# Queries and keys of a local attention held by halves of four heads

## The chip, the core and the metric

The kernel runs on one core of a Trainium2 chip. The metric is the device time of one execution in microseconds (us). Before the change three runs gave 1087.46, 1092.1 and 1095.2 us: the median is 1092.1 us.

## What is computed

Two blocks in a row on x of shape (4, 512, 128). The first is a feed-forward block of two layers, each with a local attention (windows of 64 tokens, 8 heads of 64) and a gated MLP; the second is an attention that selects keys by an index score. The change touches the queries and keys of the first:

```python
h = shift_token(x)                         # half of the channels one token later
q, k, v = split(h @ wqkv, 3)               # 8 heads of 64 each
q = l2norm(q) * qs ; k = l2norm(k) * ksc   # over the 64 of a head
def rotate_half(x): x1, x2 = split(x, 2) ; return concat([-x2, x1])   # two halves of 32
q = q * cos * scale + rotate_half(q) * sin * scale
k = k * cos / scale + rotate_half(k) * sin / scale
sim = q k^T per window of 64 with the window before it, masked
o = softmax(sim) v ; x = x + o @ wo ; then the MLP
```

## The kernel before

**Tiling.** One pass handles one of the 4 batch elements (L = 512 tokens, four tiles of 128), and the passes follow each other. A pass is `project` (L282: both layers of the local attention and their MLPs, and, between their steps, the index scores of the second block with the search for the best of them), then `bridge` (L1180) and `attend` (L1442), which are the second block. Tokens are the free axis of the projections; channels of heads are the partitions.

**What sets the order.** `project` writes for each engine one list of calls by hand, and each engine works its list strictly in order. Between engines semaphores count finished steps (`parts_ready`, `sq_ready`, `ab_ready`, `normed` and others). PSUM is cut into bank pairs X and Y (two banks of 512 columns each, used in turn through `pair(n)`), Z (two banks), W and U (one each). Before an engine's first product into a bank, `Region.start` makes PE wait until the last reader of what the bank held is done.

**Queries and keys before.** They are made in eight pairs per layer: n = 0 to 7, even ones keys, odd ones queries, two heads (128 partitions) each. For one pair:
- `qk` on PE: two products of 128x512 into the two banks of X or Y, one with the plain weights (L413), one with weights whose halves are swapped and kept in the table "rot" (L414).
- `squares` on ACT (L749) reads the plain bank; `square_sums` on PE (L422) sums four pairs' squares over each head, as four products of 32 columns side by side; `clip` on DVE (L993) and `inverse_norms` on ACT turn the sums into 1/norm; `spread` on PE (L431) lays them over the partitions of two pairs in Z.
- `sine_part` (L978, reads the swapped bank) and `cosine_part` (L987, reads the plain bank) on DVE, each 128x512 with scale and table; `add_parts` on POOL (L671) adds the two; `normalise` on DVE (L999) multiplies by Z.

**After them.** `scores` on PE: for each of four tiles the masks (L448, two products of 512 columns) and 16 products of 64 rows by 128 columns (L455; the trace shows each of these, as each product of f32, as two instructions). `row_max` (L1004) on DVE, `exps` (L761) on ACT, `norm_probs` (L675) on POOL, `prob_T` (L465) and `weigh_values` (L475) on PE, `project_heads` (L489) on PE and `x_next` (L1045) on DVE lead on to the layer's end. `values` (L439) are the projections of v.

**What lies between in layer 1.** DVE works the index search (`next_best`, `keep_indices`) between the steps of queries and keys, PE the `index_scores`, ACT their `relus` (L727), POOL `sum_heads` (first row at L645: the relus times the index weights) and `rope_products`. DVE's `rope_softplus` (L1037) is a product of 128x1024 from PSUM. At the program's start `build` (L1936) loads tables and weights and DVE folds scales into some of them (L2064 to L2088). `spin` issues products whose results nobody reads.

Of the kernel before, what the change touches and what calls it, by code (L numbers as in the profile page):

```python
# [9 lines left out]
P = 128  # L10
TILES = L // P
WIN = 64
# [29 lines left out]
def layout():  # L42
# [13 lines left out]
    for name, width in (("dkv4", 128), ("dq", CQ), ("kr4", 128), ("kr4p", 128), ("idxq", IDX_HEADS * DH),  # L56
                        ("idxk2", 128), ("qr", 256), ("qrp", 256), ("qkv", LAYERS * 3 * INNER),
                        ("rot", LAYERS * 2 * INNER), ("wo", LAYERS * 4 * D), ("w1", LAYERS * 2 * HID),
# [10 lines left out]
def constants():  # L69
# [9 lines left out]
    put("half_ones", (p[:, None] // DH == np.arange(32)[None, :] // 16))  # L79
    put("pick", (p[:, None] % 32 == 16 * (p[None, :] // DH)))  # L80
# [12 lines left out]
    sg = np.where(np.arange(DH) < DH // 2, -1.0, 1.0)  # L93
    for name, f in (("cos_q", np.cos(fr) * sc * 8.0), ("sin_q", np.sin(fr) * sc * 8.0 * sg),
                    ("cos_k", np.cos(fr) / sc), ("sin_k", np.sin(fr) / sc * sg)):
        put(name, np.tile(f.T, (2, 1)))
# [44 lines left out]
class Region:  # L141
# [3 lines left out]
    def __init__(self, full):  # L145
        self.full, self.jobs, self.read = full, {}, None

    def start(self, pe, b, job, read, count):

        assert (b, job) not in self.jobs, (b, job)  # L150
        self.jobs[b, job] = len(self.jobs) + 1
        if self.read:
            pe.wait_ge(*self.read)
        self.read = read(b, count)
# [19 lines left out]
class Signals:  # L174
# [3 lines left out]
    def __init__(self, make):  # L178
# [20 lines left out]
        self.parts_ready = sem("parts_ready", 16)  # L199
        self.ab_ready = sem("ab_ready", 16)  # L200
        self.normed = sem("normed", 16)
# [80 lines left out]
def project(nc, b, k, scope):  # L282
# [15 lines left out]
    sq = sb("sq", [P, 4, L])  # L298
    nrm = sb("nrm", [P, 2, L])
    pa, pb = sb("pa", [P, 2, L]), sb("pb", [P, 2, L])  # L300
    qT, kN = sb("qT", [P, PAIRS, L]), sb("kN", [P, PAIRS, WIN + L])
# [23 lines left out]
    def slot_of(h):  # L325

        return PAIRS * (h % 2) + h // 2
# [5 lines left out]
    NQK = 2 * PAIRS  # L333
    SHIFTS = 2 * TILES - 1

    def part(n):

        return n // 2, n % 2

    def rotated(n):  # L340
        c, which = part(n)
        return kN[:, c, WIN:] if which == K else qT[:, c, :]

    with nc.Block() as block:
        @block.tensor
        def _(pe):
# [6 lines left out]
            spin(nc, k, k.Z[:, 1, :], 4)  # L353
# [49 lines left out]
            def qk(l, n):  # L403

                c, which = part(n)
                at = (1 - which) * INNER + c * P
                reg, r = pair(n)
                r.start(pe, b, f"qk{l}.{n}", a.parts_ready, NQK * l + n + 1)
# [16 lines left out]
            def spread(l, g, p):  # L425

                rZ.start(pe, b, f"rn{l}.{g}.{p}", a.normed, NQK * l + 4 * g + 2 * p + 2)
                pe.wait_ge(*a.rn_ready(b, 2 * l + g + 1))
                for e in range(2):
                    j = 2 * p + e  # L430
                    last = mm(k.Z[:, e, :], C("pick")[quarter(j), :], nrm[quarter(j), g, :], start=True, stop=True)  # L431
# [10 lines left out]
            def scores(l, i, cs):  # L442
                reg, r = pair(i)
                pe.wait_ge(*a.normed(b, NQK * l + 2 * cs[-1] + 2))
                if 0 in cs:
# [5 lines left out]
                for c in cs:  # L451
                    for w in range(NW_T):
                        t0 = i * P + w * WIN
                        for par in range(2):
                            last = mm(reg[64 * w:64 * w + 64, par, c * P:(c + 1) * P],  # L455
                                      qT[half(par), c, t0:t0 + WIN], kN[half(par), c, t0:t0 + SLOTS],
                                      start=False, stop=True, skip_group_check=True)
                if PAIRS - 1 in cs:
# [39 lines left out]
            def variance(l):  # L498
                rY.start(pe, b, f"var{l}", a.lnh_ready, l + 1)
                pe.wait_ge(*a.sqh_ready(b, l + 1))  # L500
                mm(k.Y[:, 0, :], C("mean_ones"), sq[:, 0, :], start=True, stop=True).then_inc(rY.full, 1)
# [18 lines left out]


            qk(0, 0)
            qk(0, 1)
            qk(0, 2)
            qk(0, 3)
            qk(0, 4)
            square_sums(0, 0)
            qk(0, 5)
            qk(0, 6)
            qk(0, 7)  # L530
            spread(0, 0, 0)
            square_sums(0, 1)
            spread(0, 0, 1)
            values(0, 0)
            spread(0, 1, 0)
            values(0, 1)
            spread(0, 1, 1)
            scores(0, 0, (0, 1))
            scores(0, 0, (2, 3))
            values(0, 2)  # L540
            scores(0, 1, (0, 1))
            scores(0, 1, (2, 3))
            values(0, 3)
            scores(0, 2, (0, 1))
            scores(0, 2, (2, 3))
            prob_T(0, 0)
            scores(0, 3, (0, 1))
            scores(0, 3, (2, 3))
# [22 lines left out]
            qk(1, 0)  # L571
            qk(1, 1)
            values(1, 0)
            qk(1, 2)
            qk(1, 3)
            qk(1, 4)
            square_sums(1, 0)
            qk(1, 5)
            values(1, 1)
            qk(1, 6)  # L580
            qk(1, 7)
            spread(1, 0, 0)
# [1610 lines left out]
```

## Time and profile before

| | |
|---|---|
| time, median of three runs | 1092.1 us |
| the profiled execution, its own time | 1092.35 us |
| its span in the trace | 1090.6 us |
| busy: PE, PEld, DVE, ACT, POOL | 81%, 50%, 58%, 50%, 25% |

PE is TensorE's products, PEld its weight loads, DVE VectorE, ACT ScalarE, POOL GpSimd, SP SyncE. A busy share counts the time in which an engine has some instruction under way; PE's products overlap, and their ends are modelled. A line such as L413 is line 413 of the kernel above. The four passes take 263 us each and look alike; the text follows the first one.

### The profile page before, as it was taken

The page shows a single profiled execution, that of the slowest core. Times are in us where ns is not written, and L with a number is a line of the kernel's source. Part 1 is how long each engine was busy: PE and PEld are TensorE (multiplying, and loading weights), DVE is VectorE, ACT ScalarE, POOL GpSimd, SP SyncE. Part 2 cuts the span into 40 slices and gives each one's busy share as a digit, 9 for nine tenths or more (in the row PEclk, how much of TensorE's full clock was granted, in tenths as well). Part 3 has the DMA queues.
Part 4 walks back from the last instruction along what each step waited for, and adds up shares of the span by engine and source line. Part 5 has one row for each costly group of instructions (what it writes and reads, how often), then busy time and mean ns, then how long its engine had stood idle before and what let it go on. Part 6 is the DMA issues. An engine that isn't in the chain of part 4 may idle for free. (4 is left out here: it accounts for less than half of the span.)

```text
span 1090.6 us, 32227 instructions
## 1 busy us (share of the span) xinstructions
PE 880.1 (81%) x13860; PEld 545.0 (50%) x13892; DVE 629.7 (58%) x1271; ACT 549.0 (50%) x1570; POOL 270.2 (25%) x192
## 2 busy tenths in 40 slices
PE   2788987698698997778778898869777889877886
PEld 1345354476436346367543534637653353644764
DVE  2552995683263597676326289667423539956732
ACT  1165465264536565535634656625453654652545
POOL 0231570021032264011113248101112306700210
PEclk9999999999899999999969999989988999998998
DMA  8010011430001000242001001132100100014300
GB/s 308 1 35 1 13 24 22 89 77 13 7 10 26 11 20 16 45 94 47 6 5 35 1 10 26 22 80 70 25 7 4 35 1 20 16 23 87 70 12 6
DMA packets 80157, 38.65 MB, mean 35 GB/s; under 512 B 70864, under 2 KB 74960, under 8 KB 79696
## 3 DMA queue, kind: packets, MB, share of 16 engines
q1 hardware_dynamic: 80016, 36.60, 13.9%
q8 instruction: 110, 1.80, 0.7%
q14 instruction: 31, 0.25, 0.1%
HBM read 25.97 MB, written 1.18 MB: 25 GB/s over the span
## 5 line engine op out<-in xcount | busy, mean ns | idle before, releaser
L1696 POOL TENSOR_TENSOR SC<-SC,jrec 128x1024 f32<-128x1024 f32 x24 | 46.2, 1946 | 384.5 <-DVE jrec L1845 384.5
L1496 PE MATMUL PS<-onehot,CX 128*32 128x256 bf16 x3840 | 119.4, 276 | 27.0 <-DVE onehot L1823 13.5
L1496 PEld LDWEIGHTS PS<-onehot,CX 128*32 128x32 bf16 x3840 | 100.0, 97 | 41.8 <-issue 36.3
L1823 DVE TENSOR_SCALAR onehot<-idxb,consts 128x1024 bf16<-128x1024 f16 x160 | 84.3, 581 | 22.0 <-DMA idxb<-idx_scratch 15.7
L761 ACT ACTIVATE S<-PS,nmax 128x128 f32<-128x128 f32 x256 | 90.0, 398 | 6.1 <-DVE nmax L1004 6.1
L675 POOL TENSOR_TENSOR S<-S,rrec 128x1024 f32<-128x1024 f32 x32 | 61.0, 1905 | 78.6 <-DVE rrec L1009 78.6
L749 ACT ACTIVATE sq<-PS 128x512 f32<-128x512 f32 x64 | 38.1, 595 | 82.7 <-PE PS L414 62.1
L671 POOL TENSOR_TENSOR kN<-pa,pb 128x512 f32<-128x512 f32 x32 | 40.7, 1271 | 154.5 <-DVE pa L987 154.5
L413 PE MATMUL PS<-hT,wts 128*128 128x512 f32 x128 | 71.9, 645 | 5.1 <-ACT hT L739 4.0
L1741 ACT ACTIVATE PT<-PS 128x512 f32<-128x512 f32 x64 | 36.0, 595 | 78.8 <-PE PS L1551 78.6
L1751 ACT ACTIVATE OT<-PS 32x64 f32<-32x64 f32 x256 | 55.0, 215 | 34.3 <-PE PS L1567 31.1
L1839 DVE TENSOR_REDUCE jmax<-PS 128x8 f32<-128x2048 f32 x16 | 36.6, 2290 | 53.3 <-PE PS L1527 53.3
L1717 ACT ACTIVATE KC<-PS 128x256 f32<-128x256 f32 x64 | 24.5, 398 | 84.3 <-PE PS L1496 84.2
L414 PE MATMUL PS<-hT,wts 128*128 128x512 f32 x128 | 66.0, 597 | 0.0
L978 DVE SCALAR_TENSOR_TENSOR pb<-PS,wts,consts 128x512 f32<-128x512 f32 x64 | 47.9, 749 | 25.8 <-PE PS L414 25.5
L761 ACT ACTIVATION_READ_ACCUMULATOR S<-PS,nmax 128x1 f32 x256 | 60.9, 238 | 0.0
L1725 ACT ACTIVATE SC<-PS,jbias 128x256 f32<-128x256 f32 x128 | 58.7, 491 | 0.1
L1004 DVE TENSOR_REDUCE nmax<-PS 128x8 f32<-128x1024 f32 x32 | 39.1, 1222 | 21.8 <-PE PS L455 21.2
L489 PE MATMUL PS<-oT,wts 128*128 128x128 f32 x256 | 35.3, 284 | 18.5 <-issue 11.4
L987 DVE SCALAR_TENSOR_TENSOR pa<-PS,wts,consts 128x512 f32<-128x512 f32 x64 | 48.0, 749 | 2.0
L1855 DVE TENSOR_TENSOR fT<-PS,gate 128x128 f32<-128x128 f32 x16 | 4.7, 292 | 76.1 <-PE PS L1577 76.1
L671 POOL TENSOR_TENSOR qT<-pa,pb 128x512 f32<-128x512 f32 x32 | 40.7, 1271 | 30.6 <-DVE pa L987 30.6
(228 smaller groups left out, 1889.0 us busy)
## 6 DMA issues: line engine op xcount, KB each, us to landing
idxb<-idx_scratch SPq DMA_DIRECT2D x64, 256.0 KB, 3.8
v<-v SPq DMA_DIRECT2D x56, 128.0 KB, 2.3
wts<-weights_dram SPq DMA_DIRECT2D x1, 2560.0 KB, 21.0
consts<-consts_dram SPq DMA_DIRECT2D x1, 2291.5 KB, 8.9
qs<-qa SPq DMA_DIRECT2D x32, 64.0 KB, 2.3
x_next<-x_dram SPq DMA_DIRECT2D x4, 256.0 KB, 5.3
out<-o_sb SPq DMA_DIRECT2D x16, 64.0 KB, 1.5
wts<-weights_dram SPq DMA_DIRECT2D x1, 682.0 KB, 11.4
```

What stands on the lines that cost most here:

```text
L413: mm(reg[:, 0, :], W("qkv", l * 3 * INNER + at, P), hT[:, WIN:], start=True, stop=True)
L414: mm(reg[:, 1, :], W("rot", l * 2 * INNER + at, P), hT[:, WIN:], start=True, stop=True).then_inc(r.full, 1)
L671: nc.gpsimd.tensor_tensor(rotated(n), pa[:, n % 2, :], pb[:, n % 2, :], ALU.add).then_inc(a.ab_ready.sem, 1)
L675: nc.gpsimd.tensor_tensor(S[:, i, :, :], S[:, i, :, :], rrec[:, i, :].unsqueeze(2).broadcast_to([P, HEADS, SLOTS]), ALU.mult).then_inc(a.p ...
L761: last = op(S[:, i, h, :], reg[:, h // 4, (h % 4) * P:(h % 4 + 1) * P], ACT.Exp, bias=nmax[:, i, h:h + 1], accum_out=rsum[:, i, h:h + 1])
L978: link(ve.scalar_tensor_tensor(pb[:, n % 2, :], reg[:, 1, :], W("qks", 4 * l + 2 * (1 - which) + 1, 1), C(sin), ALU.mult, ALU.mult))
L987: ve.scalar_tensor_tensor(pa[:, n % 2, :], reg[:, 0, :], W("qks", 4 * l + 2 * (1 - which), 1), C(cos), ALU.mult, ALU.mult).then_inc(a.part ...
L1496: last = mm(bank[quarter(q), kind * 256:(kind + 1) * 256].rearrange("p (n t) -> p n t", t=16), k.CX[:, j, part, kind * 32:(kind + 1) * 32] ...
L1696: nc.gpsimd.tensor_tensor(part, part, scale.unsqueeze(2).broadcast_to([P, 4, COLS]), ALU.mult).then_inc(a.jnormed.sem, 1)
L1725: last = op(SC[:, i % 2, q, w, :], S4[:, q, w, :], ACT.Exp, bias=bias[:, i % 2, q, w:w + 1], scale=SCALE, accum_out=rsum[:, i % 2, q, w:w ...
L1751: last = op(out[:, q, :, :, :], heads[:, j::4, :, :], ACT.Copy)
L1823: last = ve.tensor_scalar(onehot[:, n % 2, j, :], k.idxb[:, n % 2, :], C("iota")[:, j:j + 1], None, ALU.is_equal)
```

## The change

The eight heads are laid out as two groups of four, for keys and queries four groups per layer instead of eight pairs (n = 0 to 3). A group fills both banks of X or Y: the low 32 channels of its four heads in one, the high 32 in the other, as four strips of 32 partitions each. Now rotating needs no swapped weights: low = low·cos − high·sin, high = high·cos + low·sin. So "rot" is not loaded (2560 KB become 1536 KB). PE makes a group with eight products of 32 weight columns; DVE takes each bank once, times cos and sin at once (128x1024, `high_parts` and `low_parts`); POOL subtracts and adds (two instructions); ACT still takes eight squares per layer, the one of the high half only after DVE has read that bank; square sums take two rounds that accumulate; `normalise` is 128x1024. A score is now the sum of two products of 32 rows, 32 in place of 16 per tile (64 instructions in place of 32), in two halves, and before its second half PE waits for its own first half (`strips_done`). The scale factors by halves are laid out once, by eight short copies on DVE at the start. The lists keep their order otherwise, with a group where two pairs stood.

```diff
             def qk(l, n):
-                mm(reg[:, 0, :], W("qkv", l * 3 * INNER + at, P), hT[:, WIN:], start=True, stop=True)
-                mm(reg[:, 1, :], W("rot", l * 2 * INNER + at, P), hT[:, WIN:],
-                   start=True, stop=True).then_inc(r.full, 1)
+                for e in range(2):
+                    for j in range(4):
+                        last = mm(reg[quarter(j), e, :], W("qkv", at + j * DH + 32 * e, 32), hT[:, WIN:],
+                                  start=True, stop=True, skip_group_check=True)
+                last.then_inc(r.full, 1)
...
             def square_sums(l, g):
-                pe.wait_ge(*a.sq_ready(b, NQK * l + 4 * g + 4))
-                for j in range(4):
-                    last = mm(k.Wb[quarter(j), :], C("half_ones"), sq[:, j, :], start=True, stop=True)
+                pe.wait_ge(*a.sq_ready(b, 2 * (NQK * l + 2 * g + 2)))
+                for e in range(2):
+                    for u in range(2):
+                        last = mm(k.Wb[quarter(2 * g + u), :], C("half_ones"), sq[:, u, e, :], start=(e == 0), stop=(e == 1),
...
-            def scores(l, i, cs):
+            def scores(l, i, m):
...
+                    pe.wait_ge(*a.normed(b, NQK * (l + 1)))
+                else:
+                    pe.wait_ge(*a.strips_done(b, TILES * l + i + 1))
+                for c in range(2):
+                    for e in range(2):
+                        for w in range(NW_T):
+                            t0 = i * P + w * WIN
+                            for par in range(2):
+                                strip = quarter(2 * m + par)
+                                last = mm(reg[64 * w:64 * w + 64, par, (2 * c + m) * P:(2 * c + m + 1) * P],
+                                          qT[strip, c, e, t0:t0 + WIN], kN[strip, c, e, t0:t0 + SLOTS],
+                                          start=False, stop=(e == 1), skip_group_check=True)
+                if m == 0:
+                    last.then_inc(a.strips_done.sem, 1)
...
             def add_parts(l, n):
+                pool.wait_ge(*a.turned_high(b, NQK * l + n + 1))
                 pool.wait_ge(*a.parts_ready(b, NQK * l + n + 1))
-                nc.gpsimd.tensor_tensor(rotated(n), pa[:, n % 2, :], pb[:, n % 2, :], ALU.add).then_inc(a.ab_ready.sem, 1)
+                turned, made = rotated(n), parts[:, n % 2, :, :, :]
+                nc.gpsimd.tensor_tensor(turned[:, 0, :], made[:, 0, 0, :], made[:, 1, 1, :], ALU.subtract).then_inc(a.ab_ready.sem, 1)
+                nc.gpsimd.tensor_tensor(turned[:, 1, :], made[:, 1, 0, :], made[:, 0, 1, :], ALU.add).then_inc(a.ab_ready.sem, 1)
...
+            def squares(l, n, e):
                 reg, r = pair(n)
-                act.wait_ge(r.full, r.nth(b, f"qk{l}.{n}"))
-                if n >= 4:
+                if e == 0:
+                    act.wait_ge(r.full, r.nth(b, f"qk{l}.{n}"))
+                else:
+                    act.wait_ge(*a.turned_high(b, NQK * l + n + 1))
...
+            def turned(l, n, e):
                 reg, r = pair(n)
...
+                return ve.scalar_tensor_tensor(parts[:, n % 2, e, :, :], reg[:, e, :].unsqueeze(1).broadcast_to([P, 2, L]),
+                                               k.qk_scale[:, 2 * l + 1 - which, e:e + 1], k.trig("kq"[which]),
+                                               ALU.mult, ALU.mult)
```

DVE's list of layer 0 and of layer 1, as it stands now:

```diff
+            high_parts(0, 0)
+            low_parts(0, 0)
+            high_parts(0, 1)
+            low_parts(0, 1)
+            high_parts(0, 2)
             clip(0, 0)
+            low_parts(0, 2)
+            high_parts(0, 3)
             normalise(0, 0)
+            clip(0, 1)
             normalise(0, 1)
+            low_parts(0, 3)
             normalise(0, 2)
             normalise(0, 3)
...
+            high_parts(1, 0)
+            low_parts(1, 0)
             rope_softplus()
+            high_parts(1, 1)
+            low_parts(1, 1)
+            high_parts(1, 2)
             next_best(0, 1)
             clip(1, 0)
+            low_parts(1, 2)
             next_best(0, 2)
+            high_parts(1, 3)
             next_best(0, 3)
             normalise(1, 0)
+            clip(1, 1)
+            low_parts(1, 3)
             normalise(1, 1)
+            keep_indices(0)
             normalise(1, 2)
             next_best(1, 0)
             normalise(1, 3)
```

Three places show what moved. The first is PE at the projections of layer 0, where `hT` is the input, `sq` the squares, `PS` the PSUM banks; before, around the first square sums (behind the fifth pair):

```order
L413 MATMUL PS<-hT,wts 128x512 [waits heads_loaded,parts_ready]
L414 MATMUL PS<-hT,wts 128x512
L422 MATMUL PS<-sq,consts 32x512 [waits sq_ready]
L422 MATMUL PS<-sq,consts 32x512 x3
L413 MATMUL PS<-hT,wts 128x512 [waits heads_loaded,parts_ready]
L414 MATMUL PS<-hT,wts 128x512
```

And now, from the first group on:

```order
L415 MATMUL PS<-hT,wts 32x512 [waits heads_loaded,hT_hi_ready,hT_lo_ready]
L415 MATMUL PS<-hT,wts 32x512 x7
L415 MATMUL PS<-hT,wts 32x512 [waits heads_loaded]
L415 MATMUL PS<-hT,wts 32x512 x7
L425 MATMUL PS<-sq,consts 32x512 [waits sq_ready]
L425 MATMUL PS<-sq,consts 32x512 x3
L415 MATMUL PS<-hT,wts 32x512 [waits heads_loaded,sq_ready,parts_ready]
L415 MATMUL PS<-hT,wts 32x512 x7
```

The square sums, which stood behind one pair more than they sum, now stand directly behind the two groups that they sum, and the third group behind them.

The second place is PE at the scores of one tile of layer 0, the masks first; `normed` counts DVE's normalisations. Before:

```order
L448 MATMUL PS<-consts 128x512 [waits parts_ready,normed]
L448 MATMUL PS<-consts 128x512
L455 MATMUL PS<-kN,qT 64x128 x8
L455 MATMUL PS<-kN,qT 64x128 [waits normed]
L455 MATMUL PS<-kN,qT 64x128 x7
L439 MATMUL PS<-wts,hT 128x512 [waits v_ready]
```

And now:

```order
L451 MATMUL PS<-consts 128x512 [waits sq_ready,parts_ready]
L451 MATMUL PS<-consts 128x512
L463 MATMUL PS<-kN,qT 64x128 [waits normed]
L463 MATMUL PS<-kN,qT 64x128 x15
L463 MATMUL PS<-kN,qT 64x128 [waits strips_done]
L463 MATMUL PS<-kN,qT 64x128 x15
L443 MATMUL PS<-wts,hT 128x512 [waits v_ready]
```

The products have doubled, the wait for the normalised groups stands ahead of all of them, and a wait for PE's own first half stands in the middle.

The third place is POOL in layer 1, at the last additions of queries and keys (`parts` are DVE's products, `relu` the index scores, `kb` a later key). Before:

```order
L671 TENSOR_TENSOR kN<-pa,pb 128x512 [waits parts_ready]
L645 TENSOR_TENSOR relu<-relu,wts 128x4x192 [waits relu_ready]
L648 TENSOR_TENSOR relu<-relu 128x2x192 [waits pool_sum]
L651 TENSOR_TENSOR score<-relu 128x192 [waits pool_sum]
L653 TENSOR_TENSOR score<-score,consts 128x128 [waits pool_sum]
L671 TENSOR_TENSOR qT<-pa,pb 128x512 [waits parts_ready]
L666 TENSOR_TENSOR kb<-pT 128x512 [waits pool_prod,ab_ready]
```

And now:

```order
L672 TENSOR_TENSOR kN<-parts 128x512 [waits parts_ready,turned_high]
L673 TENSOR_TENSOR kN<-parts 128x512
L644 TENSOR_TENSOR relu<-relu,wts 128x4x192 [waits relu_ready]
L647 TENSOR_TENSOR relu<-relu 128x2x192 [waits pool_sum]
L650 TENSOR_TENSOR score<-relu 128x192 [waits pool_sum]
L652 TENSOR_TENSOR score<-score,consts 128x128 [waits pool_sum]
L672 TENSOR_TENSOR qT<-parts 128x512 [waits parts_ready,turned_high]
L673 TENSOR_TENSOR qT<-parts 128x512
L665 TENSOR_TENSOR kb<-pT 128x512 [waits pool_prod,ab_ready]
```

Behind the index sums stood one addition of one pair's; now two stand there, a quarter of the layer's queries and keys.

## Rows read from the trace of the kernel before

**Rows 1.** The page's first part: busy time, share of the span, instructions.

```profile
PE 880.1 (81%) x13860; PEld 545.0 (50%) x13892; DVE 629.7 (58%) x1271; ACT 549.0 (50%) x1570; POOL 270.2 (25%) x192
```

**Rows 2.** Stretch, length; PE, PEld, DVE, ACT, POOL busy; clock, DMA share, GB/s.

```profile
40.70:68.90 28.20, 26.59 (x104) 9.37 (x103) 18.29 (x26) 8.39 (x14) 10.74 (x9) 1.00 0.09 19
108.90:139.50 30.60, 28.34 (x127) 11.10 (x128) 27.92 (x65) 13.68 (x22) 18.52 (x15) 1.00 0.08 18
139.50:173.40 33.90, 27.95 (x333) 20.17 (x334) 30.02 (x72) 20.32 (x78) 18.34 (x12) 0.95 0.07 14
```

**Rows 3.** Waits of DVE from 139 to 173: total, count, mean.

```profile
DVE x_next L1045 <- PE PS L489: 0.9, 1, 0.9
```

**Rows 4.** Part 5 of the page: count, busy and mean ns, idle before and releaser.

```profile
L978 DVE SCALAR_TENSOR_TENSOR pb<-PS,wts,consts 128x512 f32<-128x512 f32 x64 | 47.9, 749 | 25.8 <-PE PS L414 25.5
```

**Rows 5.** Timeline of layer 0: start, duration, engine, instruction, [idle before, releaser].

```profile
44.19 0.60 ACT L749 ACTIVATE sq<-PS 128x512 f32<-128x512 f32 x1 [3.79 <-PE PS L414]
44.19 0.75 DVE L978 SCALAR_TENSOR_TENSOR pb<-PS,wts,consts 128x512 f32<-128x512 f32 x1 [3.53 <-PE PS L414]
...
45.81 1.28 POOL L671 TENSOR_TENSOR kN<-pa,pb 128x512 f32<-128x512 f32 x1 [7.06 <-DVE pa L987]
...
51.31 1.07 PE L422 MATMUL PS<-sq,consts 128*32 128x512 f32 x8
...
52.31 1.13 PE L413 MATMUL PS<-hT,wts 128*128 128x512 f32 x2
...
54.13 1.02 PE L413 MATMUL PS<-hT,wts 128*128 128x512 f32 x2
...
59.11 0.69 DVE L999 TENSOR_TENSOR kN<-kN,PS 128x512 f32<-128x512 f32 x1 [0.41 <-PE PS L431]
...
68.94 1.23 DVE L1004 TENSOR_REDUCE nmax<-PS 128x8 f32<-128x1024 f32 x1 [0.79 <-PE PS L455]
```

**Rows 6.** The same view: scores of one tile, weight loads and products.

```profile
74.02 0.86 PEld L455 LDWEIGHTS PS<-kN,qT 64*64 64x64 f32 x32 [0.42 <-issue]
...
74.02 1.10 PE L455 MATMUL PS<-kN,qT 64*64 64x128 f32 x32
```

**Rows 7.** The same view: layer 1.

```profile
108.97 1.10 PE L413 MATMUL PS<-hT,wts 128*128 128x512 f32 x2 [1.00 <-ACT hT L739]
...
111.58 0.75 DVE L978 SCALAR_TENSOR_TENSOR pb<-PS,wts,consts 128x512 f32<-128x512 f32 x1
...
114.48 1.22 DVE L1037 SCALAR_TENSOR_TENSOR soft_kr<-PS,soft_kr 128x1024 f32<-128x1024 f32 x1
...
131.74 1.48 POOL L645 TENSOR_TENSOR relu<-relu,wts 128x768 f32<-128x768 f32 x1 [3.15 <-ACT relu L727]
...
135.51 1.26 POOL L671 TENSOR_TENSOR qT<-pa,pb 128x512 f32<-128x512 f32 x1
...
139.55 1.23 DVE L1004 TENSOR_REDUCE nmax<-PS 128x8 f32<-128x1024 f32 x1
```

**Rows 8.** The same view: DVE in the setup.

```profile
21.60 0.16 DVE L2064 TENSOR_TENSOR sig<-sig 128x1 f32<-128x1 f32 x1
...
31.78 0.57 DVE L2080 TENSOR_SCALAR wts<-wts 128x682 f32<-128x682 f32 x1 [2.86 <-PE PS L2024]
```

**Rows 9.** Stretches as in rows 2: standstills of PE and what followed.

```profile
184.20:186.50 2.30, 0.00 (x0) 0.00 (x0) 0.74 (x2) 2.29 (x4) 0.00 (x0) 1.00 0.00 0
187.00:190.50 3.50, 2.92 (x4) 0.67 (x2) 2.27 (x3) 0.69 (x1) 0.00 (x0) 0.51 0.01 2
415.80:418.30 2.50, 0.00 (x0) 0.00 (x0) 2.33 (x8) 2.10 (x9) 1.58 (x2) 1.00 0.00 0
419.50:422.50 3.00, 2.97 (x37) 2.68 (x37) 2.90 (x9) 2.84 (x16) 1.97 (x1) 0.50 0.00 0
156.00:158.00 2.00, 0.00 (x0) 0.00 (x0) 1.86 (x6) 1.65 (x6) 1.19 (x2) 1.00 0.00 0
158.00:162.00 4.00, 2.80 (x45) 2.60 (x46) 3.90 (x10) 2.81 (x16) 1.96 (x1) 1.00 0.01 4
```

More of the change, by code:

```diff
@@ L145, in __init__, with start @@
     def __init__(self, full):
-        self.full, self.jobs, self.read = full, {}, None
-    def start(self, pe, b, job, read, count):
+        self.full, self.jobs, self.read = full, {}, []
+    def start(self, pe, b, job, read, count, also=None):
         assert (b, job) not in self.jobs, (b, job)
         self.jobs[b, job] = len(self.jobs) + 1
-        if self.read:
-            pe.wait_ge(*self.read)
-        self.read = read(b, count)
+        for done in self.read:
+            pe.wait_ge(*done)
+        self.read = [read(b, count)] + ([also] if also else [])
     def more(self, b, job):
@@ L297, in project @@
     hT = sb("hT", [P, WIN + L])
[L298 to L301, printed above, removed]
+    sq = sb("sq", [P, 2, 2, L])
+    nrm = sb("nrm", [P, L])
+    parts = sb("parts", [P, 2, 2, 2, L])
+    qT, kN = sb("qT", [P, 2, 2, L]), sb("kN", [P, 2, 2, WIN + L])
     v = sb("v", [P, NW_T, TILES, INNER])
@@ L332, in project, with group @@
     K, Q = 0, 1
-    NQK = 2 * PAIRS
+    NQK = 4
     SHIFTS = 2 * TILES - 1
-    def part(n):
+    def group(n):
         return n // 2, n % 2
     def rotated(n):
-        c, which = part(n)
-        return kN[:, c, WIN:] if which == K else qT[:, c, :]
+        c, which = group(n)
+        return kN[:, c, :, WIN:] if which == K else qT[:, c, :, :]
     with nc.Block() as block:
@@ L403, in qk @@
             def qk(l, n):
-                c, which = part(n)
-                at = (1 - which) * INNER + c * P
+                c, which = group(n)
+                at = l * 3 * INNER + (1 - which) * INNER + c * 2 * P
                 reg, r = pair(n)
-                r.start(pe, b, f"qk{l}.{n}", a.parts_ready, NQK * l + n + 1)
+                r.start(pe, b, f"qk{l}.{n}", a.parts_ready, NQK * l + n + 1, a.sq_ready(b, 2 * (NQK * l + n + 1)))
                 if n == 0:
@@ L450, in scores @@
                            start=True, stop=False, skip_group_check=True)
[L451 to L458, printed above, removed]
+                    pe.wait_ge(*a.normed(b, NQK * (l + 1)))
[10 more added lines that the diff above has]
+                                          start=False, stop=(e == 1), skip_group_check=True)
+                if m == 0:
+                    last.then_inc(a.strips_done.sem, 1)
+                else:
                     last.then_inc(r.full, 1)
@@ L500, in variance @@
                 pe.wait_ge(*a.sqh_ready(b, l + 1))
-                mm(k.Y[:, 0, :], C("mean_ones"), sq[:, 0, :], start=True, stop=True).then_inc(rY.full, 1)
+                mm(k.Y[:, 0, :], C("mean_ones"), sq[:, 0, 0, :], start=True, stop=True).then_inc(rY.full, 1)
             def up(l, j):
@@ L816, in square_centred @@
                 act.wait_ge(rX.full, rX.nth(b, f"centred{l}"))
-                op(sq[:, 0, :], k.X[:, 0, :], ACT.Square).then_inc(a.sqh_ready.sem, 1)
+                op(sq[:, 0, 0, :], k.X[:, 0, :], ACT.Square).then_inc(a.sqh_ready.sem, 1)
             def log_variance(l):
@@ L2053, in _ @@
                     link(nc.vector.memset(xnT[:, 0:WIN], 0.0))
+                    scales = W("qks").rearrange("p (n e) -> p n e", e=2)
+                    for j in range(4):
+                        rows = slice(32 * j, 32 * j + 32)
+                        for e in range(2):
+                            link(nc.vector.tensor_copy(qk_scale[rows, :, e], scales[rows, :, (e + j) % 2]))
                     link(nc.vector.memset(kc4[:, 0:WIN], 0.0))
```

242 lines of the change are left out of this document (90 added, 152 removed).

## The prediction

> **What bounds the kernel now.** I read the page's shares first, then the stages, then the instructions of the stages that the change touches. No engine is full over the span: PE 81%, DVE 58%, ACT 50% [rows 1]. So I cut the first of the four passes over the batch, which are alike, into its stages. The projections of layer 0 (40.7 to 68.9) have PE at 26.6 of 28.2 us and DVE at 18.3; those of layer 1 (108.9 to 139.5) have DVE at 27.9 of 30.6, and the rest of that stage DVE at 30.0 of 33.9 [rows 2]. PE's records overlap, so its high share there means little; in layer 1 DVE is the bound: from 139 to 173 us it waited 0.9 us for PE before its last step, and hardly anywhere else [rows 3]. Whatever DVE loses before that, the pass loses. Elsewhere the first product on each pair waits for PE, 25.8 us over 64 of them [rows 4], and the scores of layer 0 then feed ACT.
>
> **What the change does to the work.** Times are of the profiled execution: span 1090.6, 1092.35 us in all, 0.25 above the median of 1092.1.
>
> PE, projections. Four strips of 32 columns side by side are what the square sums already do: four start at 51.31 and the next product at 52.31, so a set of four takes 1.00 us; a pair of full-width products takes 54.13 − 52.31 = 1.82 [rows 5]. A set in front of another needs its issue alone, 0.86 (the scores of a tile put as many columns through each of four parts of the array [rows 6]), so a group of two sets takes 1.86. Eight pairs become four groups: 14.6 us become 7.4 per layer. Square sums become two rounds, 1.86 for 1.00; the spreads halve.
>
> PE, scores. Thirty-two passes now take 0.86 us of issue and 1.10 with their tail [rows 6]. After the change there are twice as many, in two halves, and the second half waits for the end of the first: 1.10 + 0.05 + 1.10 = 2.25, so 1.15 more per tile.
>
> DVE. Sixteen products of 0.75 (128x512) [rows 4] become eight of 128x1024. No row shows these exactly; 1024 columns from PSUM with a constant factor take 1.22 [rows 7], two old ones 1.50. I take 1.28, 0.75 plus the 0.53 that the second 512 columns add between 0.69 [rows 5] and 1.22. The ends move the stage by 0.5 us down or 1.8 up per layer. Eight multiplications of 0.69 that follow each other closely become four of 1.22. DVE saves some 2.1 us per layer. ACT keeps its eight squares of 0.60, POOL its eight additions of 1.27 [rows 5], now two to a group.
>
> Setup. The eight linked copies (some 0.16 us each, as a short step beside them, 1.3 in all) lie before DVE's wait of 2.86 us for PE [rows 8] and cost nothing; without that wait they cost 1.3 once. The dropped part of the weights' load could matter once, at the program's first projection; I take 0.
>
> **The walk through layer 0.** What decides is order. Group 0 is ready at 44.19 as a pair was before [rows 5] (the first one runs on a cold clock), group 1 at 45.9, a group later with the clock up. PE's next row is now the square sums. They need the square of group 1's high half, and that square waits until DVE has read the bank: three products from 44.19, 48.05, then 0.60 on ACT, 48.7. PE stands still from 45.9 to 48.7. Queued behind the wait is group 2, and DVE waits for it: square sums to 50.6, group 2 ready at 52.4, DVE idle from 49.4. Then: high part to 53.7, clip 54.4, low part 55.7, high part 57.0, normalise to 58.3; the second square sums (their square ends 57.7) are ready at 59.6; clip 60.3, normalise 61.5, last low part 62.8. Only now can POOL add the last group, 2.54 us, to 65.4; the last normalisation ends at 66.7, and the first tile's two halves at 68.95. Before, the reduction behind that tile began at 68.94. All that was saved has gone into 3.0, 1.3 and 1.4 us of waiting. Later tiles carry their 1.15 us; ACT's exponentials hide the first two, then PE's queue reaches the transposes late and about **1.0 us** stays.
>
> **The walk through layer 1.** Between DVE's products lie its searches, so the same wait is longer. PE begins at 108.97 and has group 0, a value product of 0.86 and group 1 behind it by 113.55. DVE's first product is at 111.58 [rows 7]; three products and the 1.22 step last to 116.7, the square to 117.4: PE idle for 3.8 us, group 2 ready at 121.2, DVE idle from 118.0 (3.2 us; the search behind that product can't pass it). Second square sums: 0.75 us of DVE idle at 129.6. The last low part ends at 132.3; the index scores in that bank, their relu, and then POOL's weighted sums stand ahead of the last group's additions: POOL begins the sums at 133.5 (131.74 before [rows 7]), needs 3.8 us as before (to the addition at 135.51), and adds from 137.3 to 139.9 where one addition was enough. DVE's last normalisation waits 1.05, ends 141.2, the two halves of scores cost a wait of 1.0, and the second tile's another 1.05. Idle 7.1, saved 2.1: **5.0 us**, and nothing behind has slack [rows 3]. The first reduction comes near 143.5 instead of 139.55 [rows 7].
>
> **The clock.** PE stood still from 184.2 to 186.5 and the granted clock is 0.51 from 187.0 to 190.5, the lower level of 1.2 GHz; after the standstill of 415.8 to 418.3 it is 0.50. After that of 156 to 158 it stays at 1.00 [rows 9]. The new standstills are 2.8 us (layer 0, before square sums), 3.8 (layer 1, the same) and 3.1 (layer 1, index scores to scores at 138 to 141), all longer than the ones that a fall followed. Behind each lies work on the path: square sums and group 2, or the first tile's scores. Some 3.5 us at half speed lose 1.75; I take 1.6 + 1.75 + 1.75 = **5.1 us** per pass. Bounds: 0, and 7 if the scores of layer 0 are caught too.
>
> Sum per pass: 1.0 + 5.0 + 5.1 = 11.1; four passes 44; 1092.35 + 44 = **1136 us**.
>
> **A rule against the change.** By the rows a group costs PE 1.86 and DVE 2 × 1.28 = 2.6, so halved projections alone can't pay. The Trainium skill says as much in TensorEngine Tiling (Array Packing), section Performance Considerations: packing speeds up TensorE but not the emptying of PSUM, which may become the bottleneck. By that rule alone the stage would go at DVE's pace: that is rival 2, and it comes out faster, not slower, since DVE's work shrinks too.
>
> **The rivals.**
> 1. The waits are as walked, but the clock stays at 2.4 GHz: 4 × 6.0 = 24, **1116 us**. For it: the idle of 156 to 158 without a fall. Against: the two longer ones.
> 2. DVE's work, not PE's order, sets the stages: high part of group 2 directly behind low part of group 1. Layer 0 would then be bounded by POOL's last additions, scores near 64.3 instead of 68.9 (−4.6, +1.0 for tiles), layer 1 by DVE's 2.1 less: −5.7 per pass, **1070 us**. It decides if group 2 is ready within 0.1 us of that low part's end. Against: the square sums stand ahead of it in PE's row and their square needs DVE.
> 3. Layer 0 gains these 3.6 and layer 1 loses 5.0: +1.4 per pass, **1098 us**, no change. It needs layer 0's wait to be much shorter than 3 us.
> 4. The strips don't run side by side and a group takes 8 × 0.86 = 6.9 us: 5 more for each of 32 groups less some slack, about **1230 us**. Against: the four at 51.31 [rows 5].
>
> **Chances.** Forecast 0.52 (its own range 1122 to 1152), rival 1 0.22, rival 2 0.12, rival 3 0.10, rival 4 and anything worse 0.04. One per cent (11 us) is about what a measurement of this kernel can tell from no change. Faster is rival 2, 0.12; same is rival 3, 0.10; slower the rest, 0.78. The range from 1095 to 1156 leaves out rival 2, rival 4 and the edge of rival 3.
>
> **What would show it.** In the new profile: square sums of a layer starting about 4.5 us after group 0 is ready with PE empty before them; DVE's third high part 3 us late in both layers; the last two additions of POOL in layer 1 behind its weighted sums; the first reduction at about the old distance from the first projection in layer 0, 4 us or more later in layer 1; a group of projections at 1.9 us; a tile's scores at 2.25; granted clock 0.5 behind the standstills. The prediction is wrong if DVE goes from low part 1 to high part 2 without waiting, if the new products take 1.5 us, or if the clock holds.

## The result, and the profile after

The changed kernel takes 1177.8 us (median of four runs, 1170.0 to 1188.5) against 1091.2: ratio 1.080, interval 1.0745 to 1.0854. That is 86 us slower. The forecast was slower, but 1136 us, and 1178 lies above its range. The page's first part after, to be held beside [rows 1]:

```profile
span 1168.2 us, 34479 instructions
...
PE 909.3 (78%) x15108; PEld 568.3 (49%) x15108; DVE 611.6 (52%) x1183; ACT 550.0 (47%) x1570; POOL 268.6 (23%) x192
```

DVE does 18 us less work than before (the forecast's 2.1 per layer make 17), and the span is 78 us longer: nothing was added to an engine that would account for it, so it is waiting or slowness. The same view as [rows 2], over the first pass after: two stages of layer 0 (projections to the first reduction, then the tiles), the same two of layer 1, and then two standstills of PE, each with what followed it:

```profile
39.44:70.74 31.30, 23.02 (x160) 8.17 (x159) 15.89 (x15) 8.26 (x14) 10.51 (x9) 0.83 0.08 18
70.74:113.33 42.59, 38.70 (x434) 23.91 (x435) 13.19 (x20) 28.14 (x86) 7.59 (x4) 0.97 0.05 11
113.33:150.75 37.42, 26.05 (x183) 9.67 (x184) 26.13 (x54) 13.27 (x22) 21.00 (x17) 0.88 0.07 15
150.75:188.81 38.06, 34.21 (x423) 24.67 (x424) 29.03 (x71) 20.68 (x78) 15.66 (x10) 0.80 0.06 13
118.20:121.50 3.30, 0.00 (x0) 0.01 (x1) 3.30 (x4) 1.24 (x3) 2.93 (x3) 0.99 0.36 79
121.80:125.00 3.20, 3.20 (x16) 0.75 (x16) 0.14 (x1) 0.00 (x0) 3.20 (x3) 0.52 0.02 5
143.40:146.50 3.10, 0.04 (x1) 0.00 (x0) 1.84 (x5) 0.19 (x1) 3.02 (x3) 0.81 0.29 63
146.50:162.00 15.50, 15.27 (x138) 8.24 (x138) 7.70 (x21) 6.65 (x34) 7.10 (x6) 0.50 0.09 19
```

And the tiles of layer 1 in the first pass before, for which [rows 2] has a longer stretch:

```profile
139.55:171.49 31.94, 26.23 (x326) 19.54 (x327) 29.31 (x70) 20.32 (x78) 18.29 (x12) 0.95 0.07 14
```

The granted clock stands in the third column from the end (1.00 is 2.4 GHz, 0.50 is 1.2 GHz). Before, it was 0.95 to 1.00 in all these stages. After, it is 0.80 to 0.97; behind the standstill of 118.2 to 121.5 it is 0.52 for 3.2 us, and behind that of 143.4 to 146.5 it is 0.50 for 15.5 us, in which PE was busy for 15.27. Over the whole execution the mean clock fell from 0.952 to 0.906: time at 1.2 GHz rose from (1 − 0.952) / 0.5 × 1090.6 = 105 us to 220.

The waits of the walk are there. Timeline after, layer 0, then layer 1:

```profile
45.80 2.28 PE L425 MATMUL PS<-sq,consts 128*32 128x512 f32 x6 [2.71 <-ACT sq L746]
...
51.21 1.28 DVE L972 SCALAR_TENSOR_TENSOR parts<-PS,qk_scale,consts 128x1024 f32<-128x1024 f32 x1 [4.90 <-PE PS L415]
...
56.24 3.33 PE L425 MATMUL PS<-sq,consts 128*32 128x512 f32 x8 [0.53 <-ACT sq L746]
...
62.90 1.28 POOL L672 TENSOR_TENSOR qT<-parts 128x512 f32<-128x512 f32 x1 [5.97 <-DVE parts L972]
...
66.70 3.97 PE L463 MATMUL PS<-kN,qT 32*64 32x128 f32 x64 [2.32 <-DVE qT L997]
...
70.74 1.22 DVE L1003 TENSOR_REDUCE nmax<-PS 128x8 f32<-128x1024 f32 x1 [4.09 <-PE PS L463]
...
121.53 2.77 PE L425 MATMUL PS<-sq,consts 128*32 128x512 f32 x6 [3.36 <-ACT sq L746]
...
126.86 1.28 DVE L972 SCALAR_TENSOR_TENSOR parts<-PS,qk_scale,consts 128x1024 f32<-128x1024 f32 x1 [4.92 <-PE PS L415]
...
138.95 1.51 POOL L644 TENSOR_TENSOR relu<-relu,wts 128x768 f32<-128x768 f32 x1 [5.47 <-ACT relu L721]
...
142.69 1.27 POOL L672 TENSOR_TENSOR qT<-parts 128x512 f32<-128x512 f32 x1
...
146.56 4.06 PE L463 MATMUL PS<-kN,qT 32*64 32x128 f32 x64 [3.11 <-DVE qT L997]
...
150.75 1.22 DVE L1003 TENSOR_REDUCE nmax<-PS 128x8 f32<-128x1024 f32 x1 [3.06 <-PE PS L463]
```

PE stands still ahead of the square sums (2.7 and 3.4 us) and ahead of the scores (2.3 and 3.1 us); DVE waits 4.9 us for its third high part in both layers, some 1.7 of them for the fall (3.20 without one, in run 1 below); POOL's last additions stand behind its weighted sums. A tile of scores takes 4.0 us where the clock is low and 2.3 where it is not. The lengths of the stages, as means over the passes, worked out from the timelines (first projection to first reduction, to the next layer's first projection, and so on; the last column is bridge and second block with the next pass's start, of the three passes that have one). The kernels other than the first two are those of the next section:

| us | layer 0 to first reduction | its tiles and MLP | layer 1 to first reduction | its tiles | rest |
|---|---|---|---|---|---|
| before | 27.8 | 40.0 | 30.6 | 32.0 | 132.9 |
| after | 30.7 | 45.1 | 37.0 | 38.1 | 133.2 |
| after, standstills filled | 26.9 | 41.2 | 36.6 | 33.2 | 133.9 |
| third group first | 25.7 | 42.4 | 31.7 | 35.2 | 134.5 |
| the same, scores' standstills filled | 24.5 | 41.2 | 31.6 | 33.2 | 129.7 |
| before, scores of 32 rows | 30.4 | 48.6 | 33.1 | 34.4 | 132.7 |
| the same, standstill filled | 29.7 | 41.1 | 32.4 | 33.1 | 135.4 |
| all edits | 23.2 | 41.2 | 28.5 | 33.1 | 131.6 |

After is 2.9, 5.1, 6.4 and 6.1 us longer than before per pass. The 45.1 has one pass of 52.7 in it: there the clock stayed low for 27 us, through all four tiles. The 38.1 is alike in all four passes (38.0 to 38.2), and so is its stretch of 17 us at 0.50 to 0.51, the end of the standstill included.

### The profile page after: what moved, and what is told of

Read it like the earlier page. It is cut to its first block and busy times, and to the rows that moved or that the text cites. A ratio compares the mean times of both kernels' runs of the same rounds, so it can differ in the third digit from the quotient of the medians.

```text
span 1168.2 us, 34479 instructions
## 1 busy us (share of the span) xinstructions
PE 909.3 (78%) x15108; PEld 568.3 (49%) x15108; DVE 611.6 (52%) x1183; ACT 550.0 (47%) x1570; POOL 268.6 (23%) x192
## 5 line engine op out<-in xcount | busy, mean ns | idle before, releaser
L463 PE MATMUL PS<-kN,qT 32*64 32x128 f32 x2048 | 95.1, 339 | 23.8 <-DVE qT L997 21.7
L972 DVE SCALAR_TENSOR_TENSOR parts<-PS,qk_scale,consts 128x1024 f32<-128x1024 f32 x64 | 79.8, 1277 | 49.5 <-PE PS L415 49.1
L463 PEld LDWEIGHTS PS<-kN,qT 32*64 32x64 f32 x2048 | 75.3, 170 | 52.0 <-DVE qT L997 25.7
L415 PE MATMUL PS<-hT,wts 128*32 128x512 f32 x512 | 76.1, 656 | 4.0 <-ACT hT L733 4.0
L425 PE MATMUL PS<-sq,consts 128*32 128x512 f32 x128 | 43.3, 808 | 32.6 <-ACT sq L746 32.6
L1814 DVE TENSOR_REDUCE jmax<-PS 128x8 f32<-128x2048 f32 x16 | 36.6, 2288 | 57.0 <-PE PS L1502 57.0
L1692 ACT ACTIVATE KC<-PS 128x256 f32<-128x256 f32 x64 | 24.5, 399 | 80.3 <-PE PS L1471 80.2
L672 POOL TENSOR_TENSOR kN<-parts 128x512 f32<-128x512 f32 x16 | 20.3, 1266 | 177.5 <-DVE parts L972 177.5
L767 ACT ACTIVATE v<-PS 128x512 f32<-128x512 f32 x32 | 19.1, 596 | 85.3 <-PE PS L443 85.2
L759 ACT ACTIVATION_READ_ACCUMULATOR S<-PS,nmax 128x1 f32 x256 | 56.3, 220 | 0.0
L775 ACT ACTIVATE pT<-PS 128x1024 f32<-128x1024 f32 x32 | 32.9, 1029 | 33.6 <-PE PS L475 33.5
```

The source lines that it names most:

```text
L415: last = mm(reg[quarter(j), e, :], W("qkv", at + j * DH + 32 * e, 32), hT[:, WIN:], start=True, stop=True, skip_group_check=True)
L425: last = mm(k.Wb[quarter(2 * g + u), :], C("half_ones"), sq[:, u, e, :], start=(e == 0), stop=(e == 1), skip_group_check=True)
L463: last = mm(reg[64 * w:64 * w + 64, par, (2 * c + m) * P:(2 * c + m + 1) * P], qT[strip, c, e, t0:t0 + WIN], kN[strip, c, e, t0:t0 + SLOTS ...
L759: last = op(S[:, i, h, :], reg[:, h // 4, (h % 4) * P:(h % 4 + 1) * P], ACT.Exp, bias=nmax[:, i, h:h + 1], accum_out=rsum[:, i, h:h + 1])
L972: return ve.scalar_tensor_tensor(parts[:, n % 2, e, :, :], reg[:, e, :].unsqueeze(1).broadcast_to([P, 2, L]), k.qk_scale[:, 2 * l + 1 - wh ...
```

## The experiments

**1. Fill PE's standstills.** Unread full-width products where PE waits. Theory C says that the clock makes the difference to the forecast, theory S that it is the doubled scores themselves.

```diff
             def square_sums(l, g):
...
+                if g == 0:
+                    spin(nc, k, k.Wb, (11, 14)[l])
...
             def spread(l, g):
...
+                if l == 0 and g == 0:
+                    spin(nc, k, k.Z[:, 0, :], 9)
...
             def scores(l, i, m):
...
+                    if i == 0:
+                        spin(nc, k, reg[:, 0, :], (10, 13)[l])
```

> The changed kernel, with unread full-width products of PE put into its standstills ahead of the first square sums of both layers, the first spread of layer 0, and the first scores of both layers (11, 14, 9, 10 and 13 of about 0.21 us). Theory C: no fall there, so the time comes to what the forecast's walk gives without the clock, 1116 us, at most 1130; granted clock 0.94 or more; the tiles of layer 1 take 33 to 34 us from first reduction to the layer's end in place of 38. Theory S: the low stretch of the tiles comes anyway, 1155 us or more.

Measured 1119.4 us, ratio 1.027 (1.020 to 1.035). The second pass, its four stages:

```profile
310.81:337.66 26.85, 24.94 (x190) 8.90 (x190) 15.89 (x15) 8.26 (x14) 10.53 (x9) 0.99 0.10 21
337.66:378.87 41.21, 37.32 (x434) 23.48 (x435) 13.18 (x20) 28.11 (x86) 7.58 (x4) 1.00 0.05 11
378.87:414.16 35.29, 29.94 (x210) 10.61 (x211) 26.13 (x54) 13.26 (x22) 19.38 (x15) 0.95 0.07 16
414.16:447.45 33.29, 28.70 (x423) 22.39 (x423) 29.29 (x70) 20.48 (x78) 17.31 (x11) 0.95 0.07 14
```

The clock is 0.95 to 1.00 again in this pass, with none of the waits for DVE and POOL taken away. So the clock costs (1.080 − 1.027) × 1091 = 58 us of the 86 (the two intervals leave some 10 either way), and what is left, some 30 us, is what the waits and the scores cost: 7.5 per pass where the forecast had 6.0. A part of these 7.5 is still the clock: a fall is left in the projections of layer 1, behind the second square sums. It is longer in the first and the last pass, shown here, where that stage takes 38.1 and 37.8 us; in the other two it lasts 3.5 us and the stage 35.3:

```profile
124.00:137.50 13.50, 11.59 (x34) 4.55 (x36) 9.04 (x18) 4.76 (x9) 5.66 (x7) 0.50 0.00 0
946.50:953.50 7.00, 7.00 (x19) 2.56 (x20) 5.54 (x12) 3.35 (x5) 6.62 (x7) 0.52 0.17 36
```

**2. Fill one standstill.** Only the 13 products ahead of the first scores of layer 1.

```diff
+                    if l == 1 and i == 0:
+                        spin(nc, k, reg[:, 0, :], 13)
```

> The changed kernel, with unread products in one place only: 13 ahead of the first scores of layer 1, while PE waits for the last normalisation. Theory C: the low stretch of 17 us at these tiles, some 6 to 8 us per pass, is gone: 1145 to 1153 us. Theory S: 1170 us or more, the low stretch comes a little later.

Measured 1145.7 us, ratio 1.052 (1.046 to 1.057). Some 3 us of products per pass that nobody reads (13 of them took 2.98 us in run 1's timeline) save some 31 us in all, (1.080 − 1.052) × 1091; the tiles of layer 1 take 33.3 us in place of 38.1, which is 19 of them, and the rest lies in stages that the edit does not touch. As theory C had it.

**3. The third group first.** It takes the standstill ahead of the square sums away instead of filling it.

```diff
             qk(0, 1)
-            square_sums(0, 0)
             qk(0, 2)
+            square_sums(0, 0)
             qk(0, 3)
...
             qk(1, 1)
-            square_sums(1, 0)
             qk(1, 2)
+            square_sums(1, 0)
             values(1, 1)
```

> The changed kernel, with the third group of each layer put ahead of the first square sums on PE; all other lists as they are. If the waits ahead of the square sums are what the forecast says (3.0 us in layer 0, 3.2 in layer 1, and a fall of the clock behind each worth 1.6 to 1.75), they go: 5 to 9 us per pass, 1142 to 1158 us, DVE's third high part directly behind its second low part. If the square sums' wait is only moved (the next wait takes its place), 1168 us or more.

Measured 1113.2 us, ratio 1.024 (1.017 to 1.030): two moved lines give back (1.080 − 1.024) × 1091 = 61 us, more than expected. DVE's third high part of layer 0 now waits 0.40 us, for POOL, in place of 4.9. The standstill ahead of the scores is still there, and the low clock behind it, but shorter than the 15.5 us above in three of the four passes (the tiles of layer 1 take 34.7, 33.1, 34.6 and 38.4 us). Layer 1 of the first pass, standstill and what followed:

```profile
132.60:135.60 3.00, 0.00 (x0) 0.00 (x0) 1.74 (x5) 0.10 (x1) 2.92 (x3) 1.00 0.26 58
135.80:142.50 6.70, 6.63 (x72) 3.85 (x76) 3.29 (x11) 0.86 (x2) 5.11 (x4) 0.51 0.01 2
```

The two stages that held the square sums' waits and falls give back 5.0 and 5.3 us per pass, close to the expectation's 3.0 + 1.6 and 3.2 + 1.75. The rest of the gain lies in the tiles behind them (2.7 and 2.9 us per pass), where the low clock was shorter; why it was shorter there, no run shows.

**4. Third group first, and the scores' standstills filled.** The edit of run 3 with 10 and 13 products ahead of the first scores.

> The changed kernel with the third group ahead of the first square sums, and unread products ahead of the first scores of both layers (10 and 13): neither the waits of the square sums nor the falls. Against the run with unread products in all standstills (1119 us) it tells what the waits alone are worth. If the walk holds (3.0 us per pass in each layer, of which layer 0 can win some 3 and layer 1 some 3): 1095 to 1104 us. If that kernel's order only paid because the clock held: 1110 to 1119 us.

Measured 1085.5 us, ratio 0.994 (0.991 to 0.998), better than either theory. Against run 1 it is (1.027 − 0.994) × 1091 = 36 us, 9 per pass. By the stages the square sums' waits are worth 2.4 us in layer 0 and 5.0 in layer 1 (3.7 against the two passes of run 1 with the short fall); the rest of the 9 lies where this edit does nothing. Without those waits and without these falls the changed kernel is 0.6% faster than the one before (0.2 to 0.9%).

**5. Scores of 32 rows alone.** Why did the clock stay low for so long? The kernel before, with its weights, DVE and POOL work untouched, gets only the new scores.

```diff
-                pe.wait_ge(*a.normed(b, NQK * l + 2 * cs[-1] + 2))
                 if 0 in cs:
+                    pe.wait_ge(*a.normed(b, NQK * (l + 1)))
...
-                for c in cs:
+                if 0 not in cs:
+                    pe.wait_ge(*a.strips_done(b, TILES * l + i + 1))
+                for c in range(PAIRS):
...
+                            strip = quarter(2 * par + (0 if 0 in cs else 1))
...
-                                      qT[half(par), c, t0:t0 + WIN], kN[half(par), c, t0:t0 + SLOTS],
+                                      qT[strip, c, t0:t0 + WIN], kN[strip, c, t0:t0 + SLOTS],
```

> The kernel before, with nothing changed but the scores: each product of 64 rows becomes two of 32 rows, in two halves with PE's wait for its own first half. Theory S (the doubled scores cost the time by themselves: more PE work, and PE's clock does not hold under products of 32 rows): 6 to 10 us per pass, 1115 to 1135 us, with new low-clock stretches at the tiles of layer 1. Theory C (the clock falls only behind PE's standstills, which this kernel does not have, and the doubling itself is worth the 1.0 per pass of the forecast): 1094 to 1102 us, granted clock about 0.95 as before.

Measured 1152.9 us, ratio 1.057 (1.051 to 1.062): more than both theories allowed. The first half of a tile waits for all normalised pairs here, so PE has a standstill of 1.46 us ahead of the first scores that was not there before. Standstill and wait had to be told from the products.

**6. The wait alone.** Scores of 64 rows, but the same wait for all pairs.

```diff
-                pe.wait_ge(*a.normed(b, NQK * l + 2 * cs[-1] + 2))
+                pe.wait_ge(*a.normed(b, NQK * (l + 1)))
```

> The kernel before with its scores of 64 rows, but the first half of a tile's scores waits for all eight normalised pairs, as in the run with 32 rows. It tells what of that run's 1153 us is the wait alone. Theory S2 (the products of 32 rows hold the clock down): the wait alone costs 1 to 2 us per layer and falls of at most 3.4 us, 1092 to 1112 us. Theory W (the wait alone brings the long low stretches): 1135 us or more.

Measured 1096.5 us, ratio 1.008 (1.004 to 1.011).

**7. As many products, twice as tall.** Run 5 with each product of 64 rows made twice.

```diff
-                            strip = quarter(2 * par + (0 if 0 in cs else 1))
+                            strip = half(par)
```

> The kernel before, with every product of 64 rows made twice, in two halves with the wait between them: as many products, in the same places, as in the run with 32 rows (1153 us), only twice as tall. Its scores count double, so its output differs from the reference's. If the height of the products decides whether the clock holds behind the same standstill: about the 1123 us of the run with 32 rows and unread products, 1112 to 1130 us, no low stretch of 10 us or more at the tiles. If the doubled number of products decides: 1140 to 1158 us.

Measured 1120.8 us, ratio 1.025 (1.016 to 1.034).

**8. 32 rows, standstill filled.** Run 5 with 6 and 3 unread products ahead of the first scores; PE's wait for the normalised pairs stands behind them.

```diff
+                    if i == 0:
+                        spin(nc, k, reg[:, 0, :], (6, 3)[l])
```

> The kernel before with scores of 32 rows, and unread full-width products in the standstill ahead of the first tile's scores (6 in layer 0, 3 in layer 1). If low stretches begin only behind a standstill and the 32-row products merely keep the clock from coming back: 1095 to 1118 us, no stretch of 10 us or more at the tiles. If products of 32 rows bring the clock down by themselves: 1135 us or more.

Measured 1122.9 us, ratio 1.028 (1.022 to 1.034). These four belong together. The scores of a layer 0: first the wait alone (run 6), standstill and what followed:

```profile
332.70:334.10 1.40, 0.00 (x0) 0.00 (x0) 1.29 (x2) 0.00 (x0) 0.00 (x0) 1.00 0.80 176
334.70:352.00 17.30, 15.45 (x235) 10.30 (x235) 6.72 (x10) 14.44 (x69) 6.06 (x4) 1.00 0.11 25
```

32 rows (run 5):

```profile
348.15:349.55 1.40, 0.00 (x0) 0.00 (x0) 1.28 (x2) 0.00 (x0) 0.00 (x0) 1.00 0.81 179
351.50:378.50 27.00, 26.74 (x284) 18.56 (x281) 5.92 (x8) 11.57 (x53) 5.69 (x3) 0.50 0.07 16
```

The same number of products with 64 rows (run 7):

```profile
65.05:66.45 1.40, 0.00 (x0) 0.00 (x0) 1.28 (x2) 0.00 (x0) 0.00 (x0) 1.00 0.82 180
67.00:84.00 17.00, 16.65 (x319) 11.38 (x318) 5.78 (x8) 11.95 (x55) 5.69 (x3) 1.00 0.11 26
```

32 rows with the standstill filled (run 8), from ahead of the first scores to the end of the MLP:

```profile
65.00:110.00 45.00, 41.12 (x505) 25.77 (x503) 14.24 (x22) 27.88 (x85) 7.58 (x4) 1.00 0.07 16
```

Behind the same standstill the clock holds with products of 64 rows, few or twice as many, and is 0.50 for 27 us with products of 32 rows. With the standstill filled it holds with 32 rows too. Over the four passes run 5 has low stretches of some 14, 27, 3 and 27 us at these tiles, runs 6, 7 and 8 none. So at these tiles it takes both together, the standstill and the short products behind it; how long the clock then stays low, 3 us or 27, differs from pass to pass with the same products. Filling it is worth (1.057 − 1.028) × 1091 = 31 us. Run 7 against run 8 says that at full clock 32 rows cost what 64 rows cost: 1120.8 and 1122.9 us.

**9. Full-width products behind the fall.** The changed kernel, eight unread products ahead of the second tile of layer 1.

```diff
+                    if l == 1 and i == 1:
+                        spin(nc, k, reg[:, 0, :], 8)
```

> The changed kernel, with eight unread full-width products ahead of the second tile's scores of layer 1 (1.7 to 3.4 us of PE), behind the fall. If the low clock lasts as long as PE runs the 32-row products, full-width ones bring it back: the low stretch of 17 us at these tiles shrinks to 10 or less, time 1160 to 1178 us. If the low stretch has its length whatever PE does: still 17 us, 1180 to 1192 us.

Measured 1169.7 us, ratio 1.073 (1.064 to 1.082), inside the expected time and no clear gain over the change itself. Layer 1 of the second pass, with the inserted products at 428 to 431:

```profile
420.50:430.50 10.00, 8.27 (x72) 4.87 (x74) 4.69 (x12) 2.46 (x12) 6.50 (x6) 0.52 0.08 17
431.00:440.50 9.50, 9.41 (x127) 5.98 (x126) 6.13 (x15) 4.99 (x23) 2.06 (x2) 1.00 0.01 2
441.50:451.50 10.00, 10.00 (x114) 7.99 (x110) 7.24 (x17) 6.08 (x22) 7.53 (x5) 0.50 0.01 3
```

The clock came back with them, after 10 us (421.0 to 431.0) in place of 17.5 in this pass of the changed kernel (425.0 to 442.5, the end of the standstill included in both), and fell again at 441, while PE was busy throughout. So a fall doesn't always need a standstill, and a burst behind a fall gives no lasting cure.

**10. The last group on POOL and DVE.** With run 3's edit; the last group's additions and its normalisation ahead of the index work.

```diff
-            sum_heads(1)
             add_parts(1, 3)
+            sum_heads(1)
             rope_sums()
...
             normalise(1, 2)
-            next_best(1, 0)
             normalise(1, 3)
+            next_best(1, 0)
```

> The changed kernel with the third group ahead of the first square sums, and in layer 1 the last group's two additions on POOL ahead of the weighted index sums, DVE's last normalisation ahead of the next search. If the last group's wait is on the path as the forecast says (some 3 us of layer 1 per pass), 1098 to 1106 us against 1113 with the first edit alone. If the index search that is now late takes its place: 1110 us or more.

Measured 1107.4 us, ratio 1.014 (1.007 to 1.021) against 1.024 (1.017 to 1.030) of run 3. That lies between its two expected times, and the intervals overlap, so this run settles nothing by itself.

**11. All edits.** Runs 3 and 10, on DVE `low_parts(·, 3)` directly behind `high_parts(·, 3)` in both layers, and 3 and 8 unread products ahead of the first scores.

> All edits together: third group ahead of the first square sums; on DVE the last low part directly behind the last high part in both layers; in layer 1 the last additions ahead of the weighted index sums and the last normalisation ahead of the next search; 3 and 8 unread products ahead of the first scores. By the stages of the runs so far: layer 0 to its first reduction 23.5 us (27.8 before), tiles 41.2 (40.0), layer 1 29.3 (30.6), tiles 33.1 (31.9), so 3.2 us less per pass than before: 1073 to 1085 us. If the doubled scores eat what the shorter projections save: 1086 to 1098 us.

Measured 1083.1 us, ratio 0.992 (0.989 to 0.996): 0.8% faster than the kernel before, near the upper end of what was expected. Its first pass:

```profile
39.02:62.73 23.71, 20.01 (x163) 6.53 (x163) 15.70 (x14) 8.15 (x14) 10.55 (x9) 1.00 0.11 24
62.73:103.95 41.22, 37.35 (x434) 23.48 (x435) 13.19 (x20) 28.14 (x86) 7.59 (x4) 1.00 0.05 11
103.95:132.43 28.48, 24.46 (x191) 8.61 (x192) 25.51 (x54) 13.17 (x22) 20.14 (x16) 1.00 0.09 20
132.43:165.56 33.13, 28.90 (x423) 22.20 (x423) 29.31 (x71) 20.57 (x78) 16.60 (x11) 0.95 0.07 15
```

By the means of the table the halves do pay in the projections, 4.6 us in layer 0 and 2.1 in layer 1; the doubled scores take 1.2 back in each layer's tiles. That would be 4.3 per pass, and the ratio gives 2.1: the trace is of the fastest of the twelve executions (1070.0 us), and where the others lose the difference is not shown.

## Why the prediction was wrong

**Right: the work.** A product of 128x1024 on DVE takes 1277 ns (taken: 1.28 us); a tile's scores at full clock 2.29 us (2.25); strips run side by side, so rival 4 is out.

**Right: the order decides.** The forecast had PE idle 2.8 and 3.8 us ahead of the square sums; it was 2.7 and 3.4. It had group 2 ready at 52.4, with the first product at 40.7; it came at 51.2, with that at 39.4. That this distance fits (11.7 and 11.8 us) is luck: group 0 was ready 2.0 us after its first product (41.45), where the walk took over 3.5 from a pair of before, and the walk's time holds no fall, while the trace's has one. DVE's wait itself was right: 3.0 forecast, 3.20 without a fall (run 1, first pass):

```profile
48.42 1.28 DVE L978 SCALAR_TENSOR_TENSOR parts<-PS,qk_scale,consts 128x1024 f32<-128x1024 f32 x1 [3.20 <-PE PS L415]
```

Rival 2 needed the third group behind DVE's low part without a wait; run 3 made it so, and with it layer 0 takes 24.5 us (run 4).

**Right in sum: the time without the clock.** Rival 1 said 1116, and run 1 gave 1119. Stage by stage it is 0.9 less in layer 0 (forecast 0), 1.2 more in its tiles (1.0), 6.0 more in layer 1, but 4.7 in the two passes with the short fall (4.0 to the first reduction), and 1.2 more in the tiles behind it (1.0). With the 4.7 that is 6.2 us per pass where the forecast had 6.0, with two misses of 0.9 and 0.7 that offset each other.

**Wrong: the size of the clock.** The step that failed is "Some 3.5 us at half speed lose 1.75; I take 1.6 + 1.75 + 1.75 = 5.1 us per pass", with its bounds of 0 and 7. It measured 58 / 4 = 14.5. With 14.5 in place of 5.1 the sum gives 1092 + 4 × 20.5 = 1174 us, and 1177.8 was measured. That falls follow the standstills was right, with one exception: in the third pass the clock held behind the 3.35 us ahead of layer 1's square sums. Term by term, from the stages of the change against those of run 1, for layer 1's square sums against the change's own third pass:

| fall | forecast, us | measured, us per pass |
|---|---|---|
| behind layer 0's first square sums | 1.6 | 1.7 (DVE's wait of 4.90 against 3.20) |
| behind layer 1's first square sums | 1.75 | 1.2 (1.6 in each of three passes: 37.4 against 35.8 in the third) |
| behind layer 1's first scores | 1.75 | 4.9 (38.1 against 33.2) |
| behind layer 0's second square sums and first scores, to the first reduction | 0 | 2.0 (30.7 against 26.9, less the 1.7) |
| the same, in layer 0's tiles | 0 | 3.9 (45.1 against 41.2, with one pass at 52.7) |

They add up to 13.7. So two of the three terms had about the right size where a fall came. The third was mis-sized, and two falls were left out of the sum: behind the second square sums of layer 0 (57 to 60 us) and behind its first scores (67 to 73, named only as the upper bound, at 1.9 us; the last two rows hold 5.9). The length of 3.5 us came from [rows 9], where products of 128 rows follow the standstills. Behind the scores of the changed kernel stand products of 32 rows, and the clock was low for 15.5 us in layer 1. But the trace of before could have warned: it holds longer stretches too, in the second block, as this one with PE busy for most of it:

```profile
811.50:818.50 7.00, 6.14 (x31) 4.11 (x34) 0.58 (x2) 2.39 (x4) 0.00 (x0) 0.51 0.04 11
```

With the upper bound of 7 the sum gives 1144 us; the 12 us that the end of the range, 1156, left above that were not enough.

## What to carry to other kernels

A list that is in order for eight small steps can be out of order for four large ones: where a sum over a batch stood one step behind its batch, it must stand one step behind after regrouping too. Two moved lines were worth 61 us here. And where products get shorter, in rows, look at each place where PE waits ahead of them: a few unread full-width products in that wait (some 3 us of them per pass in run 2) saved some 31 us here.

## What the hardware did that was not expected

The lower clock can last long with PE busy: 15.27 of 15.50 us at 0.50 in layer 1, and 26.74 of 27.00 in run 5. The Trainium skill, TensorE: Matmul & The Clock Gate, section "Part 1: The HAM clock gate", says that "the default state is throttled, and activity releases the throttle". Here a PE that the profile counts as busy did not always release it; the measurement decides. At the tiles of layer 0 the long stretches came with products of 32 rows behind a standstill (run 5), the same number of products with 64 rows held the clock (run 7), and in run 9 it came back with full-width ones at 431 us. But products of 32 rows are not needed for a long stretch: in the second block of run 6, with products of 64 and 128 rows, PE was busy for 12.81 of 13.50 us at 0.50:

```profile
176.00:189.50 13.50, 12.81 (x135) 7.74 (x135) 4.27 (x4) 9.46 (x11) 0.00 (x0) 0.50 0.11 26
```

What ends a low stretch, and what made the clock fall again at 441 us in run 9, without a standstill, was not settled.
